# Moving the fold of each tile, and the two steps behind it, five to seven slots later in a DLRM tower on eight cores

**Trace summary.** How to read it: one execution, slowest core, us unless ns; L and a number is a source line. 1 busy time by engine, 2 the same in 40 slices (tenths; PEclk the granted TensorE clock), 3 DMA queues, 4 the chain that set the end, 5 groups by cost and what they waited for, 6 DMA issues and landing times.

```text
span 205.1 us, 3354 instructions; the slowest of 8 cores (199.5 to 205.1 us)
## 1 busy us (share of the span) xinstructions
PE 173.7 (85%) x966; PEld 130.6 (64%) x966; DVE 148.1 (72%) x471; ACT 110.5 (54%) x365; POOL 95.2 (46%) x108
## 2 busy tenths in 40 slices
PE   7905989489899996997499989989991999995995
PEld 3305835367588774785287658867881778784883
DVE  1129998987999967994697999999926668863002
ACT  2026299624876794066476675679672459723001
POOL 3854884926884378855333423615324453340000
PEclk9975799958999999799679999999997579997579
DMA  5997930654207968799597617805598752750000
GB/s 94 271 255 238 288 120 3 108 97 77 38 8 133 168 120 254 162 199 231 135 210 144 110 30 125 147 11 102 107 310 153 130 103 38 133 90 0 3 0 0
DMA packets 17286, 25.36 MB, mean 124 GB/s; under 512 B 3171, under 2 KB 9572, under 8 KB 17268
## 3 DMA queue, kind: packets, MB, share of 16 engines
q0 software_dynamic: 7648, 12.33, 36.6%
q1 hardware_dynamic: 9620, 12.83, 21.1%
HBM read 12.30 MB, written 0.00 MB: 60 GB/s over the span
## 4 chain that ended last, share of the span: by engine, by line
DMA 31%; PE 28%; POOL 12%; issue 12%; DVE 11%; ACT 5%; DVEq 0%; POOLq 0%; ACTq 0%
DMA acc_p<-tmp 26%; POOL raw L455 8%; PE l0bank L854 6%; DMA raw<-tables_dram,idx 3%; PE yq L896 3%; PE yq L897 3%; PE yq L898 3%; PE gx L903 3%; DVE z L385 3%; DVE acc_d L734 2%; PE yq L893 2%; POOL acc_p L488 2%; DVE z_lo L698 1%; ACT w_hi L534 1%; DVE acc_d L756 1%
## 5 line engine op out<-in xcount | busy, mean ns | idle before, releaser
L488 POOL DMA_DIRECT2D acc_p<-tmp x46 | 41.2, 904 | 70.5 <-ACT tmp L584 36.1
L584 ACT ACTIVATE tmp<-yq,xs 128x128 f32<-128x128 f32 x208 | 58.8, 388 | 25.0 <-DMA acc_p<-tmp 9.6
L734 DVE SCALAR_TENSOR_TENSOR acc_d<-yq,xs,acc_d 128x128 f32<-128x128 f32 x208 | 57.3, 344 | 10.0 <-PE yq L898 8.9
L896 PE MATMUL yq<-w_hi,h_hi 128*128 128x512 f32 x117 | 53.6, 458 | 6.4 <-DVE acc_d L734 5.9
L897 PE MATMUL yq<-w_lo,h_hi 128*128 128x512 f32 x117 | 48.0, 410 | 0.0
L898 PE MATMUL yq<-w_hi,h_lo 128*128 128x512 f32 x117 | 47.9, 409 | 0.0
L455 POOL DMA_INDIRECT raw<-tables_dram,idx x32 | 33.5, 1047 | 8.0 <-issue 7.3
L854 PE MATMUL l0bank<-z,w 128*128 128x128 f32 (+1 forms) x124 | 29.8, 376 | 4.5 <-DVE z L385 3.9
L896 PEld LDWEIGHTS yq<-w_hi,h_hi 128*128 128x128 f32 x117 | 23.7, 202 | 11.8 <-DVE acc_d L734 7.0
L854 PEld LDWEIGHTS l0bank<-z,w 128*128 128x128 f32 x124 | 22.8, 232 | 11.7 <-issue 4.5
L898 PEld LDWEIGHTS yq<-w_hi,h_lo 128*128 128x128 f32 x117 | 23.3, 199 | 5.5
(11 more groups left out here) (94 smaller groups left out, 234.3 us busy)
## 6 DMA issues: line engine op xcount, KB each, us to landing
acc_p<-tmp POOLq DMA_DIRECT2D x46, 256.0 KB
w_sb<-w_dram SPq DMA_DIRECT2D x8, 512.0 KB, 4.7
w_sb<-w_dram SPq DMA_DIRECT2D x16, 256.0 KB
w<-wt_dram SPq DMA_DIRECT2D x1, 768.0 KB
w<-w0a_dram SPq DMA_DIRECT2D x1, 704.0 KB
gbuf<-w0b_dram SPq DMA_DIRECT2D x1, 640.0 KB
raw<-tables_dram,idx POOLq DMA_INDIRECT x32
z<-wt_dram SPq DMA_DIRECT2D x1, 512.0 KB
```

What stands on the lines that cost most here:

```text
L488: nc.gpsimd.dma_start(acc_p[:, t % 2, chain, :], tmp[:, TMP_INDEX[k] % TMPS, :], accum_op=ALU.add).then_inc(pool_add[chain], 16)
L584: ins = nc.scalar.activation(out[:, m * N:(m + 1) * N], yq[:, k % YBANKS, m * N:(m + 1) * N], ACT.Copy, scale=xs[:, t, i:i + 1])
L734: ins = nc.vector.scalar_tensor_tensor(out=acc[:, cols], in0=yq[:, k % YBANKS, cols], scalar=xs[:, t, i:i + 1], in1=acc[:, cols], op0=ALU. ...
L896: nc.tensor.matmul(bank, h0_hi[:, g % 2, lhs], w1_hi[:, rhs], start=True, stop=False)
```

**Starting point.**

| what | value |
|---|---|
| time, median of 3 (range) | 206.8 us (206.25 to 207.18) |
| the profiled execution | 206.87 us |
| its span, slowest core (core 5); all cores | 205.1 us; 199.5 to 205.1 us |
| busy of the span: TensorE, VectorE, ScalarE, GpSimd | 85%, 72%, 54%, 46% |
| mean granted clock of core 5 | 0.883 |
| accumulating DMAs acc_p<-tmp, on the chain that ended last | 46 issues; 26% of the span |
| ScalarE scaling into tmp (L584), one of four of a quad | 388 ns |
| GpSimd making a chunk of w1_lo (L462), 2 chunks | median 2632 ns |

**Task.**

```python
def _cin_layer(x0, xi, W):
    F0_, Fi, Fn = (x0.shape[1], xi.shape[1], W.shape[-1])
    Wr = W.reshape(F0_, Fi, Fn)
    return jnp.einsum('bid,bjd,ijn->bnd', x0, xi, Wr)
h = x                                  # (samples, 64, 16)
outs = []
for W in (W0, W1, W2):                 # each gives 128 channels
    h = _cin_layer(x, h, W)
    outs.append(h)
z = jnp.sum(jnp.concatenate(outs, axis=1), axis=-1)
h = jnp.concatenate([z, dense_ctx], axis=1)
h = jnp.maximum(h @ W_top1 + b_top1, 0.0)
h = jnp.maximum(h @ W_top2 + b_top2, 0.0)
y = h @ W_top3
```

**Change tried.** The four steps of a tile's fold move from slots 2 to 5 of the next tile to slots 7 to 10, the rounding of h1 from slot 6 to 11 (its low part, one slot later, from 7 to 12), the product G from slot 11 to 13, and the making of the block diagonal from slot 14 to 12. The last tile's fold stays behind the loop. All eight chunks of w1_lo are made on VectorE; the slots of some high and low parts move. The roles are mixed anew: within a middle tile the accumulating DMAs sit at slots 4, 6, 8, 10, 12, 14 instead of 3, 4, 6, 8, 10, 12. Over all tiles D goes from 60 to 55 quads, V from 6 to 11, and the accumulating DMAs stay 46; in the last tile they go from 5 to 4.

```diff
 ROLES = [
-    "DDDPFPVPDPPDPDVD",
-    "DFPPVPDPPVPDPDDD",
-    "FPDPPDPDPDPDPDDD",
-    "FPDPPDPDPDPDPDDD",
-    "FPDPPDPDPDPDPDDD",
-    "FPDPPDPDPDPDPDDD",
-    "FPDPPDPDPDPDPDDD",
-    "FPPDPPDPDPDDVDVD",
+    "DDFPPDPVPDPPDVPD",
+    "FPDPPVPDPDPVPDPD",
+    "FDPDPVPDPDPDPDPD",
+    "FDPDPVPDPDPDPDPD",
+    "FDPDPVPDPDPDPDPD",
+    "FDPDPVPDPDPDPDPD",
+    "FDPDPDPDPDPDPDDD",
+    "FPPDPDPDPDVDVVDD",
 ]
...
-HIGH_AT = [-1, -1, -1, -1, -1, 0, 9, 8]
-LOW_AT = [-1, -1, 0, 7, 1, 9, 11, 10]
-POOL_CHUNKS = [2, 5]
+HIGH_AT = [-1, -1, -1, -1, -1, 0, 7, 9]
+LOW_AT = [-1, -1, 0, 3, 1, 6, 9, 11]
...
-FOLD_SLOTS = [2, 3, 4, 5]
-H1_SLOT = 6
-G_SLOT = 11
-BD_SLOT = 14
+FOLD_SLOTS = [7, 8, 9, 10]
+H1_SLOT = 11
+G_SLOT = 13
+BD_SLOT = 12
...
-            def w1_low(c):
-                cols = slice(c * CH * N, (c + 1) * CH * N)
-                pool.wait_ge(w1_hi_ready, HIGH_ORDER.index(c) + 1)
-                nc.gpsimd.tensor_tensor(w1_lo[:, cols], stage[c].rearrange("p i n -> p (i n)"), w1_hi[:, cols].bitcast(F32),
-                                        ALU.subtract).then_inc(w1_lo_pool, 1)
...
-            for c in DVE_LOWS:
+            for c in LOW_ORDER:
                 if LOW_AT[c] == EARLY:
                     w1_low(c)
             low(0)
             for s in range(SLOTS):
                 t, q = s // QUADS, s % QUADS
-                for c in DVE_LOWS:
+                for c in LOW_ORDER:
                     if LOW_AT[c] == s:
                         w1_low(c)
```

More of the change, by code:

```diff
@@ L104 @@
 EARLY = -1
-HIGH_AT = [-1, -1, -1, -1, -1, 0, 9, 8]
-LOW_AT = [-1, -1, 0, 7, 1, 9, 11, 10]
-POOL_CHUNKS = [2, 5]
+HIGH_AT = [-1, -1, -1, -1, -1, 0, 7, 9]
+LOW_AT = [-1, -1, 0, 3, 1, 6, 9, 11]
 HIGH_ORDER = sorted(range(CHUNKS), key=lambda c: HIGH_AT[c])
 LOW_ORDER = sorted(range(CHUNKS), key=lambda c: LOW_AT[c])
-POOL_LOWS = [c for c in LOW_ORDER if c in POOL_CHUNKS]
-DVE_LOWS = [c for c in LOW_ORDER if c not in POOL_CHUNKS]
 HIGH0_AFTER = 3
@@ L280, in tower @@
         w1_hi_ready = sem("w1_hi_ready")
-        w1_lo_dve = sem("w1_lo_dve")
-        w1_lo_pool = sem("w1_lo_pool")
+        w1_lo_ready = sem("w1_lo_ready")
         w2_in = sem("w2_in")
@@ L434, in _ @@
             sp.wait_ge(w1_hi_ready, CHUNKS)
-            sp.wait_ge(w1_lo_dve, len(DVE_LOWS))
-            sp.wait_ge(w1_lo_pool, len(POOL_LOWS))
+            sp.wait_ge(w1_lo_ready, len(LOW_ORDER))
             bring_base(3)
@@ L509, in _ @@
                 lookup(g, k)
-            for c in POOL_LOWS:
-                if LOW_AT[c] == EARLY:
-                    w1_low(c)
             pool.wait_ge(consts_in, 16 * 3)
             for s in range(SLOTS):
-                for c in POOL_LOWS:
-                    if LOW_AT[c] == s:
-                        w1_low(c)
                 if s % QUADS == BD_SLOT:
@@ L667, in w1_low @@
                 nc.vector.tensor_tensor(w1_lo[:, cols], stage[c].rearrange("p i n -> p (i n)"), w1_hi[:, cols].bitcast(F32),
-                                        ALU.subtract).then_inc(w1_lo_dve, 1)
+                                        ALU.subtract).then_inc(w1_lo_ready, 1)
             def turn(g, n):
@@ L880, in quad @@
                 for c in CHUNKS_AT.get(k, ()):
[L882 to L885, removed]
+                    pe.wait_ge(w1_lo_ready, LOW_ORDER.index(c) + 1)
                 if k >= YBANKS:
```

**Effect.** Change in run time: +6.2%.

The kernel after takes 219.35 us (216.6 to 220.64), beside 206.53 us before: ratio 1.062, interval 1.054 to 1.070. The profiled execution took 219.81 us, on its slowest core a span of 218.0 us. The forecast was 199 us: faster, and it came out slower by 12.8 us. Times are medians of all executions, also of those in which a die ran at a lower clock and longer, and ratios with their intervals leave these out (without them the kernel before with only the new slots took 206.8 us in place of 208.3, and the kernel after with G at slot 15 205.8 in place of 207.8).

What follows compares the result with a forecast made beforehand. Bound by VectorE and a wait in its order. Of 14 us (fold waits, part of the waits for TensorE, little change in VectorE work) a little over half counted: 206.8 - 7.8 = 199 us, range 193.5 to 204.5.

Steps and rivals of the forecast that it cites:

- The fold's 13.9 us of waits go: VectorE's add of acc_p in the fold: nearly all 13.9 us of waits for accumulating DMAs should go, 0.6 behind the loop.
- Of 14 us a little over half is the gain, 7.8 us: Whole kernel: others partly take over what VectorE no longer waits for, so 7.8 us of 14 us is gained.
- TensorE may wait 0.5 us in front of each G, 3 us in all, mostly hidden under full banks: Before G in each tile: h1's low part comes one slot ahead, not four; 3 us TensorE wait, mostly hidden.
- VectorE's work changes by 0.8 us, ScalarE gets 7.8 us and has room: Engine work: VectorE 6.9 us less, 3.7 and 2.4 us more, together 0.8 us less; ScalarE 7.8 us more, with room.
- The clock no longer dips behind the gaps: TensorE behind its gaps: no more clock dips, so part of VectorE's 8.9 us of waits for TensorE goes.
- The strongest way to end slower: Main loop: VectorE's waits change name, TensorE waits before G, clock sits low more often; 209 us; slower by over 0.5%: 0.09.

**Why the prediction was wrong.**

**The main cause of the 12.8 us is the new mix of roles (11.3 us came back when it alone was undone), and the nearness of G to the low part of h1 took away all that the later fold gave.** Four corners show it. With only the slots moved, the kernel took 208.3 us beside 207.7. With only the roles and w1_lo moved it took 216.4 us beside 206.9. With both, 219.35 us beside 206.5. With the old roles put back into the full change it took 208.1 us; so w1_lo on VectorE, with the old mix at least, is worth nothing either way, and the roles 11.3 us. The two causes are not a sum: with the old mix, G two slots later (slot 15) was worth 4.6 us (208.3 to 203.7; the four executions of the first spread over 4 us, so it may be as little as 2), with the new one 11.5 us (219.35 to 207.8). Seen from the other side, the new mix cost 11.3 us with the later fold and G at 13, 9.5 us with the old slots, and only some 4 us with the later fold and G at 15.

- *The fold's 13.9 us of waits go.* Right: 0.1 us is left, and tiles 3 and 6 shrank from 24.0 to 20.2 us and from 18.9 to 14.9 us.
- *Of 14 us a little over half is the gain, 7.8 us.* Too large, but this alone would not have turned the sign. With the old roles and G at slot 15 the later fold gave 3.2 us (203.7 beside 206.9). A tile that had no such wait cannot gain, and tiles 1 and 4 grew from 21.1 to 22.9 us and from 17.3 to 18.9 us.
- *TensorE may wait 0.5 us in front of each G, 3 us in all, mostly hidden under full banks.* This step failed in size and in kind. The low part of h1 is made at slot 12 of VectorE's order and G stands at slot 13 of TensorE's. Before, TensorE was one to four quads ahead when VectorE started the low part. After, it was one quad ahead each time, and from tile 2 on it stood in every tile until VectorE had caught up with it. It was idle in front of G for 11.3 us as a mean of the cores, 10.5 us of it in the loop, where 3 us had been counted; before these were 3.4 and 0.5 us. The full banks hide TensorE's stop, but not what comes behind it: VectorE finds no quads, 24.3 us of waits for matmuls against 8.9. With three slots between them, in the full change with G at slot 15, these were 2.8 us in front of G on the mean, and 10.3 us of VectorE on the slowest core. The wait of the fold had been taken from VectorE and given to TensorE.
- *VectorE's work changes by 0.8 us, ScalarE gets 7.8 us and has room.* Near enough as sums (VectorE 148.1 to 147.3 us; ScalarE 110.5 to 117.1 us, 6.6 us more) and wrong as a step, and this is the step that brought the loss: the roles were priced by how much work each engine gets, not by where it sits. With w1_lo on VectorE and the old slots they cost 9.5 us. Two paths were seen. First, the accumulating DMA of tile 0 moved from slot 5 to 4, ahead of three lookups in place of two; GpSimd waited 11.6 us there for ScalarE (2.5 us before), the last of the lookups started 4.1 us later, and TensorE stood 4.6 us for the base of the next group (1.0 before), in a tile where it has no slack: before, tile 1 took 21.1 us at full clock with TensorE busy for 20.2 of 21 us. Putting back tile 0's roles alone brought 219.35 to 215.3 us, but tile 1 only from 29.4 to 28.4 us, and it took the clock level of 0.81 from six of the eight cores, so how much of the 4 us is the lookups stays open. Second, the clock.
- *The clock no longer dips behind the gaps.* Half right: the time at 0.50 (1.2 GHz) fell from 27.3 to 22.2 us. But the cores, six of them from 58 to 63 us on and two from 28 us, were granted 0.81, between the two levels, for 134.5 us as a mean, where the kernel before had 1.00 (2.4 GHz). With W1 as zeros and the same instructions that level vanished; the kernel with new roles and old slots fell from 216.4 to 211.9 us, so there the clock is 4.5 to 5 of 9.5 us. The full change fell only from 219.35 to 217.1 us (12.8 to 9.4 us above the kernel before), as TensorE, faster again, stood 17.9 us in front of G in place of 11.3. The clock is part of the cause and not the whole of it.
- *The strongest way to end slower* named the waits in front of G and ScalarE's share, at 209 us. It had the mechanism of G and not its price, and nothing of the roles' own cost; that ScalarE would hold the banks was not seen (0.8 us of waits for a bank after, 7.0 before).

Open stays which of the new roles in tile 1 costs the rest: with tile 0's roles back tile 1 still took 28.4 us, with all roles back 25.3 us (21.1 before). Open stays, too, what in them brings the clock of 0.81. In the timed runs a die's median clock lay at 0.82 or less in 6 of 8 cases with the full change and 7 of 8 with new roles and old slots, in 5 of 20 with new roles and G at 15, in 2 of 8 with only tile 0's roles back, in none of 38 with old roles and new slots, whatever w1_lo and G did, and in 1 of 92 with the kernel before. So the roles of tile 0 seem to have a part in it, and they are not all of it.

**What to carry to other kernels.**

When a wait on one engine is moved away, look at who consumes the result and how many slots ahead of the producer that consumer usually runs: the distance must cover its lead, or the lead is lost once per round (here 11.3 us of standing TensorE, and two slots more took 11.5 us off the time). A table that says which engine takes which piece is also a table of when in-order queues get blocked; price its first rows, with what stands behind them in the queue, before its sums. And where two slow-downs lie over each other, taking away one shows little (219.35 to 217.1 us for the clock), so try each alone from the old kernel as well as undone from the new one.

**What the runs showed of the hardware that was not expected.**

A granted clock of 0.81 came and went with the mix of roles, though the number of matmuls was the same (966). The profiled run of the kernel before had it on no core, the full change on all eight (134.5 us as a mean). With G at slot 15 it was on six cores; with the old mix and the new slots on two (22.7 us as a mean), and also on two with tile 0's roles or all roles put back. It came in pairs: cores 0 and 1, 2 and 3, 4 and 5, or 6 and 7 had it together, each pair's starts within 0.3 us, while the other pair of the same die could be without it. In the kernels with the new mix in tile 0 it began at 58 to 63 us on nearly all cores that had it, in those with the old mix there at 92 to 99 us. It went when one operand of the main loop was zero (134.5 us to 0 us). With the same zeros the kernel before kept its time (207.1 beside 207.7 us). The kernel before may have it too, rarely: in one of 46 of its timed executions a die's median clock was 0.795, and the time 211.7 us.

The Trainium skill (TensorE: Matmul & The Clock Gate, Seeing it yourself) says that an all-core kernel should reckon with 1.95 GHz for sustained dense matmuls; here the trace differs for the kernel before, whose eight cores stayed at 1.00 for stretches of 51 us in tiles 3 to 5.
